# Building the mixing matrices of an adaptive feed-forward kernel on batch rows, and placing them by DMA

## Chip, cores and metric

The kernel runs on one core of one Trainium2 chip. The metric is the device time of one execution in microseconds (us). The kernel before takes 172.98 us as the median of three runs (172.44, 172.98 and 173.93).

## What is computed

`x` is 128 samples of 32 rows and 512 columns. For each sample a small network on its condition gives eight attention weights; these blend eight 32x32 matrices into one mixing matrix per sample (`agg_w`) and one bias per row (`agg_b`). The mixed rows go through a linear layer, a low-rank expert branch is added, and `x` is added at the end:

```python
h = gelu(cond @ W0 + b0);  h = gelu(h @ W1 + b1)
att = softmax(h @ W2 + b2)                              # (128, 8)
agg_w = einsum('bk,koi->boi', att, weight[..., 0])      # 128 matrices of 32x32
agg_b = att @ bias_k
y = einsum('boi,bih->boh', agg_w, x) + agg_b[:, :, None]
result = y @ W_base.T + b_base                          # 512 -> 512
ax = y @ A_w.T;  probs = softmax(y @ router_w.T)        # 16 and 8 columns
mixed = einsum('bsr,erq,bse->bsq', ax, cores, probs)
out = x + result + 2.0 * mixed @ B_w.T
```

## The kernel before

Four samples make one tile of 128 rows, so there are 32 tiles, in four groups of eight. Each engine has its instruction stream written out by hand; semaphores join the streams. TensorE's stream is one long sequence: a preparation, and then one step per tile. `mix` (line 410) multiplies the tile's `x` by a 128x128 block-diagonal matrix in `ablk` that holds the four samples' mixing matrices; it runs two tiles ahead of `product` (line 422), the linear layer. `product` is three products per weight chunk, since each operand is split into a high and a low part. The first half of `product` also yields the 24 columns of the low-rank branch and of the router. `core_product`, `tail` and `z_transpose` do the expert branch, one tile behind.

The preparation is what the change touches:

- The condition network (lines 474 to 489) ends in `clog`; ScalarE takes its exponential `cexp`, VectorE divides by the sum.
- The eight matrices are loaded as `kw`, split into high and low (lines 782 and 784), and rearranged on 24 partitions in `kwS` by three DMAs of SyncE (line 278). The attention weights, split likewise and stacked three times (`att3`), are transposed into `attS`.
- 32 products of 24x32 weights against `attS` (line 506), in four rounds of eight, give the mixing matrices with the input row on the partition. ScalarE and VectorE copy them from the accumulators to the block diagonals of `ablk` (lines 621 and 774, four copies per round). Rounds three and four reuse accumulators, and so wait for copies.
- The linear layer's weight `Wb_sb` comes in four chunks on SyncE's queue. Chunk 0 is issued early, chunks 1 to 3 stand behind the waits for `kw_h` and `kw_l` (lines 294 to 301). Each is transposed on TensorE (`transposes_w`, line 466), copied to its high part by ScalarE (`high_w`) and to its low part by VectorE (`low_w`).
- Column sums of the weights, which carry the bias through the linear layer, are made by reductions of VectorE and ScalarE (`sum_w`, line 761, and lines 651 and 658) and turned by one transpose (`column_sums`, line 536) in the step of tile 0.
- `keep_busy` (line 460) is spare transposes on the identity, at places where TensorE would else wait.
- Small rows for the bias (`bias_rows`, line 315; `tail_w`, lines 320 and 327) go by DMA from SyncE's queue.

The loads of `x` share SyncE's queue: tiles 0 to 3 in the preparation, the others as buffers come free; stores too.

Of the kernel before, what the change touches and what calls it, by code (L numbers as in the profile page):

```python
# [11 lines left out]
P = 128  # L32
GROUP = 8

WARM = {"start": 9, "condT": 3, "h1": 2, "h2": 4, "clog": 9, "agg2": 4, "agg3": 4}


def adaln_ffn(nc, x, cond, W0, b0, W1, b1, W2, b2, weight, bias_k, W_base, b_base, A_w, B_w,
# [13 lines left out]
    KW, KB = KC * CH * CH // P, KC * CH // P  # L52
    AC = 8
    STACK = 3 * KC
# [10 lines left out]
    with ExitStack() as ctx:  # L65
# [30 lines left out]
        att = sb("att", [P, KC])  # L96
        att_h = sb("att_h", [P, KC], F32R)
        att3 = sb("att3", [P, 3, KC])
        attS = sb("attS", [STACK, P], F32R)
        kw = sb("kw", [P, KW])  # L100
        kw_h = sb("kw_h", [P, KW], F32R)
        kw_l = sb("kw_l", [P, KW], F32R)
        kb = sb("kb", [P, KB])
        kb_h = sb("kb_h", [P, KB], F32R)
        kb_l = sb("kb_l", [P, KB], F32R)
        kwS = sb("kwS", [STACK, CH + 1, CH], F32R)
# [13 lines left out]
        wsum_parts = sb("wsum_parts", [P, O // P, DC])  # L120
        scrap = sb("scrap", [P, O // P, P])
        scrap_ar = sb("scrap_ar", [SM, D])
        wsum_col = sb("wsum_col", [P, O // P])
        wsum_a = sb("wsum_a", [SM, 1])
        wsum_hl = sb("wsum_hl", [O // P, 2, P], F32R)
# [25 lines left out]
        agg_banks = [pq[:], pm[1][:], pm[0][:], pq[:]]  # L151
        w_banks = [pm[0][:, 0], pm[0][:, 1], pm[1][:, 0], pm[1][:, 1]]
        arT = pz[:, P:P + DC * SM]
        bwT = pm[1][0:R, 1]
        wsumT = pm[1][0:O // P, 0, 0:P]
        wsum_bc = pz[:, 0:SM]
# [13 lines left out]
        def yT_bank(g, j):  # L170
# [11 lines left out]
        rows_back = sem("rows_back")  # L182
        tail_rows = sem("tail_rows")
# [7 lines left out]
        crinv_ok, att_ok, att3_ok, attT_ps, attS_ok = (  # L191
            sem("crinv_ok"), sem("att_ok"), sem("att3_ok"), sem("attT_ps"), sem("attS_ok"))
        kw_h_ok, kw_l_ok, kwS_back = sem("kw_h_ok"), sem("kw_l_ok"), sem("kwS_back")
        kb_h_ok, kb_l_ok, kbS_back = sem("kb_h_ok"), sem("kb_l_ok"), sem("kbS_back")
        aggw_ps, ablk_a, ablk_d = sem("aggw_ps"), sem("ablk_a"), sem("ablk_d")
        aggb_ps, aggb_hl_ok, aggb_col_ok = sem("aggb_ps"), sem("aggb_hl_ok"), sem("aggb_col_ok")
        arT_ps, arT_h_ok, arT_l_ok = sem("arT_ps"), sem("arT_h_ok"), sem("arT_l_ok")
        wT_ps, wT_h_ok, wT_l_ok = sem("wT_ps"), sem("wT_h_ok"), sem("wT_l_ok")
        wsum_parts_ok, wsum_last_ok, wsum_a_ok, wsum_col_ok, wsum_ps = (
            sem("wsum_parts_ok"), sem("wsum_last_ok"), sem("wsum_a_ok"), sem("wsum_col_ok"), sem("wsum_ps"))  # L200
# [15 lines left out]
        final_ok = [sem("final_ok0"), sem("final_ok1")]  # L216

# [54 lines left out]
        def _(sp):  # L272
            def load_wb(k):
                sp.dma_start(Wb_sb[:, :, k * P:(k + 1) * P],
                             W_base[:, k * P:(k + 1) * P].rearrange("(c p) d -> p c d", p=P)).then_inc(ld_wb[k], 16)

            def stack_kw(n, part):
                sp.dma_start(kwS[n * KC:(n + 1) * KC, 0:CH, :].bitcast(F32),  # L278
                             part[:].bitcast(F32)).then_inc(kwS_back, 16)

            def stack_kb(n, part):
                sp.dma_start(kwS[n * KC:(n + 1) * KC, CH, :].bitcast(F32),
                             part[:].bitcast(F32)).then_inc(kbS_back, 16)
# [14 lines left out]
            stack_kw(2, kw_l)  # L298
            load_wb(1)
            load_wb(2)  # L300
            load_wb(3)
            load_x(0, 0)
            load_x(0, 1)

# [603 lines left out]
```

## Time and profile before

| what | value |
|---|---|
| median of three runs | 172.98 us |
| span of the profiled execution | 172.3 us |
| TensorE busy | 163.7 us, 95% of the span |
| VectorE, ScalarE, GpSimd busy | 104.7, 62.8 and 20.4 us |
| chain that ended last | 90% TensorE |
| bytes moved | 18.51 MB, mean 107 GB/s |

The profile lists, for one execution, each engine's busy time, the chain of work that ended last, the costliest groups of instructions and the DMA issues. The span runs from the first to the last instruction; the measured time has some more around it. PE is TensorE's matrix products, DVE VectorE, ACT ScalarE, POOL GpSimd, and SPq SyncE's queue, which issues DMAs. TensorE is busy nearly all the time after the preparation, so that a change in the preparation moves the end by as much as it moves the start of the steady steps.

### The profile page before, as it was taken

The numbers are of one execution on the slowest core, as the hardware profiler recorded it, in microseconds if no ns is written. First come the engines' busy times: TensorE is split into PE (matmuls) and PEld (weight loads), VectorE is DVE, ScalarE is ACT, GpSimd is POOL, SyncE is SP. The second block draws the span as 40 slices with busy tenths as digits, with TensorE's granted clock in tenths as the row PEclk, the third lists the DMA queues.
The fourth block names the chain that finished last, engine by engine and source line by source line (L and its number), as shares of the span: only waits on it lengthen the run. The fifth ranks groups of instructions, "written<-read, shape, count | busy, mean of one in ns | idle before, by whom it ended". The sixth has DMA issues, their size and how long they took to land.

```text
span 172.3 us, 3809 instructions
## 1 busy us (share of the span) xinstructions
PE 163.7 (95%) x1320; PEld 159.4 (93%) x1320; DVE 104.7 (61%) x301; ACT 62.8 (36%) x199; POOL 20.4 (12%) x55
## 2 busy tenths in 40 slices
PE   6829999999999999999999999999999999999992
PEld 6717799999999999999999999999999999999991
DVE  4746436766666666666666666665656566665673
ACT  3615845533333333333333333333333333333320
POOL 7980000100000000000000000000000000000000
PEclk9985559999999999999999999999999999999999
DMA  2387000463433323333242333333333331111113
GB/s 54 82 215 237 0 0 17 156 215 124 122 122 121 126 95 114 106 116 122 78 152 102 118 111 122 122 122 122 122 122 122 122 122 61 65 61 61 68 56 127
DMA packets 13660, 18.51 MB, mean 107 GB/s; under 512 B 2823, under 2 KB 5539, under 8 KB 13645
## 3 DMA queue, kind: packets, MB, share of 16 engines
q1 hardware_dynamic: 13324, 18.22, 32.2%
q0 software_dynamic: 320, 0.10, 0.4%
q8 instruction: 8, 0.13, 0.3%
q14 instruction: 8, 0.06, 0.1%
HBM read 9.77 MB, written 8.39 MB: 105 GB/s over the span
## 4 chain that ended last, share of the span: by engine, by line
PE 90%; DVE 3%; DMA 2%; SPq 1%; ACT 1%; issue 1%; POOL 0%; DVEq 0%; POOLq 0%
PE pm L433 52%; PE px L418 18%; PE pm L456 4%; PE pz L447 4%; DMA Wb_sb<-in_L_ffn_W_base_dram 2%; PE pz L442 2%; PE pm L469 2%; PE pq L433 1%; PE pq L464 1%; DVE kw_h L782 1%; PE px L464 1%; SPq L278 1%; PE pq L506 1%; PE pm L506 1%; PE pq L418 1%
## 5 line engine op out<-in xcount | busy, mean ns | idle before, releaser
L433 PE MATMUL pm<-WT_h,yT_h 128*128 128x280 f32 (+1 forms) x248 | 76.1, 307 | 0.0
L433 PE MATMUL pm<-WT_l,yT_h 128*128 128x280 f32 (+1 forms) x248 | 70.7, 285 | 0.0
L433 PE MATMUL pm<-WT_h,yT_l 128*128 128x280 f32 (+1 forms) x248 | 70.6, 285 | 0.0
L433 PEld LDWEIGHTS pm<-WT_l,yT_h 128*128 128x128 f32 x248 | 46.9, 189 | 0.0
L433 PEld LDWEIGHTS pm<-WT_h,yT_h 128*128 128x128 f32 x248 | 46.8, 189 | 0.1
L433 PEld LDWEIGHTS pm<-WT_h,yT_l 128*128 128x128 f32 x248 | 46.7, 188 | 0.0
L418 PE MATMUL px<-ablk,x_sb 128*128 (+1 forms) x248 | 35.3, 287 | 0.0
L418 PEld LDWEIGHTS px<-ablk,x_sb 128*128 128x128 f32 x248 | 31.0, 196 | 0.3 <-issue 0.2
L396 POOL CAST tail_s<-bias_rows 3x128 fp32r (+1 forms) x32 | 9.3, 292 | 142.8 <-PE pm L456 124.8
L714 DVE SCALAR_TENSOR_TENSOR small<-wsum_s,aggb_col,pm 128x24 f32<-128x24 f32 x31 | 7.4, 239 | 30.8 <-PE pm L433 30.7
L607 ACT ACTIVATE tail_s<-pz 96x128 fp32r<-96x128 f32 x31 | 8.5, 273 | 46.6 <-PE pz L447 46.6
L752 DVE TENSOR_TENSOR out_sb<-pm,x_sb 128x512 f32<-128x512 f32 x31 | 21.4, 691 | 4.8 <-PE pm L456 2.8
L703 DVE TENSOR_TENSOR yT_l<-px,yT_h 128x512 fp32r<-128x512 f32 (+1 forms) x32 | 21.1, 663 | 1.7 <-ACT yT_h L592 1.7
L602 ACT ACTIVATE zT_h<-pz 128x128 fp32r<-128x128 f32 x31 | 8.6, 277 | 34.9 <-PE pz L442 34.9
L592 ACT ACTIVATE yT_h<-px 128x512 fp32r<-128x512 f32 x31 | 18.5, 597 | 6.8 <-PE px L418 5.2
L726 DVE SCALAR_TENSOR_TENSOR z<-small,rinv,eprob 128x128 f32<-128x128 f32 x32 | 11.3, 352 | 3.3
L456 PE MATMUL pm<-tail_w,tail_s 128*128 128x256 f32 x62 | 12.4, 282 | 0.0
L703 DVE TENSOR_TENSOR zT_l<-pz,zT_h 128x128 fp32r<-128x128 f32 x31 | 9.0, 290 | 4.8 <-ACT zT_h L602 3.2
L703 DVE TENSOR_TENSOR tail_s<-pz,tail_s 16x128 fp32r<-16x128 f32 x31 | 8.8, 284 | 3.2 <-ACT tail_s L607 1.0
L597 ACT ACTIVATE eprob<-small,nmax 128x8 f32<-128x8 f32 x32 | 9.6, 300 | 3.0 <-DVE nmax L718 1.3
L456 PEld LDWEIGHTS pm<-tail_w,tail_s 128*128 128x128 f32 x62 | 9.5, 189 | 0.1
L442 PE MATMUL pz<-ident,z 128*128 128x128 f32 x31 | 8.4, 272 | 0.0
(137 smaller groups left out, 158.2 us busy)
## 6 DMA issues: line engine op xcount, KB each, us to landing
x_sb<-in_x_dram SPq DMA_DIRECT2D x32, 256.0 KB, 2.7
out_dram<-out_sb SPq DMA_DIRECT2D x31, 256.0 KB, 2.0
Wb_sb<-in_L_ffn_W_base_dram SPq DMA_DIRECT2D x4, 256.0 KB, 3.6
out_dram<-out_sb SPq DMA_DIRECT2D x2, 128.0 KB, 1.8
W_sb<-in_L_cond_W_dram SPq DMA_DIRECT2D x2, 64.0 KB, 2.1
cond_sb<-in_cond_dram SPq DMA_DIRECT2D x1, 64.0 KB, 1.9
kwS<-kw_h SPq DMA_DIRECT2D x2, 32.0 KB
bias_rows<-aggb_hl SPq DMA_DIRECT2D x3, 16.0 KB, 2.8
```

The lines of the kernel that those rows point to most:

```text
L396: pool.tensor_copy(tail_s[BIAS:BIAS + 3, par, :], bias_rows[BIAS:BIAS + 3, bass.ds(m * P, P)]).then_inc(brow_ok, 1)
L418: last = pe.matmul(yT_bank(g, j)[:, k * P:(k + 1) * P], x_sb[:, j, k * P:(k + 1) * P], moving, start=True, stop=True)
L433: last = pe.matmul(pm_of(g, j)[:, half, 0:COLS[half]], s[:, j % YBUFS, k, :], w[:, k, half, 0:COLS[half]], start=(k == 0 and n == 0), stop ...
L442: pe.transpose(pzT(g, j), z[:].rearrange("p e r -> p (e r)"), ident[:]).then_inc(zT_ps, 1)
L456: pe.matmul(pm_of(g, j)[:, half, 0:OH], tail_s[:, par, :], tail_w[:, half * OH:(half + 1) * OH], start=False, stop=True, skip_group_check= ...
L592: act.activation(yT_h[:, j % YBUFS].rearrange("p c t -> p (c t)"), yT_bank(g, j), ACT.Copy).then_inc(yT_h_ok, 1)
L597: act.activation(eprob[:], small[:, R:SM], ACT.Exp, bias=nmax[:, 0:1], accum_out=esum[:, 0:1]).then_inc(eprob_ok, 1)
L602: act.activation(zT_h[:], pzT(g, j), ACT.Copy).then_inc(zT_h_ok, 1)
L607: act.activation(tail_s[0:BIAS, j % 2, :], pmT(g, j), ACT.Copy).then_inc(mT_h_ok, 1)
L703: return dve.tensor_tensor(out_, whole, high.bitcast(F32), ALU.subtract)
L726: dve.scalar_tensor_tensor(out=z[:], in0=small[:, 0:R].unsqueeze(1).to_broadcast([P, E, R]), scalar=rinv[:, 0:1], in1=eprob[:].unsqueeze(2 ...
L752: dve.tensor_tensor(out_sb[:, j, :].rearrange("p (h o) -> p h o", h=2), pm_of(g, j)[:, :, 0:OH], x_sb[:, j, :].rearrange("p (h o) -> p h o ...
```

## The change

- The eight matrices are loaded as `kw8` on 8 partitions, as they lie in memory. TensorE transposes `cexp` itself (not divided by its sum) to `attT`, and two fp32 products of 512 columns give all mixing matrices with the **sample** on the partition. VectorE copies one half, ScalarE the other, into `agg_sb`, and multiplies by the inverse sum there.
- From `agg_sb` the matrices go to the block diagonals by DMA from SyncE's queue: tiles 0 and 1 by eight DMAs straight from `agg_sb` (`place`), the rest over a scratch `aggd` in device memory: one write of the whole, four DMAs for tiles 2 to 7 (`a_near`), and four for tiles 8 to 31 (`a_far`), each in runs of 32 numbers. `mix` waits for `a_tile`, `a_near` or `a_far`.
- The four chunks of `W_base` are issued at the head of ScalarE's stream. VectorE makes the high part of chunk 0.
- Column sums are 16 products of a matrix of ones with the finished weights, ahead of the first `mix`; the reductions and their buffers go. The transposes of `B_w` and the `low_rank_weights` move ahead of the first `mix` too.
- Of the spare transposes those behind h2, clog, agg2 and agg3 go (21), and eight come ahead of the first `mix`.
- The high and low parts of the bias matrix are made by GpSimd.

```diff
-WARM = {"start": 9, "condT": 3, "h1": 2, "h2": 4, "clog": 9, "agg2": 4, "agg3": 4}
+WARM = {"start": 9, "condT": 3, "h1": 2, "A": 8}
+        aggd = nc.dram_tensor("aggd", (P, CH, CH), F32).ap()
 # SyncE
+            def place(t):
+                for q in range(SPT):
+                    b = t * SPT + q
+                    sp.dma_start(ablk[q * CH:(q + 1) * CH, t, q, :], agg_sb[b:b + 1, :, :]).then_inc(a_tile[t], 16)
+            def place_many(t0, t1, done):
+                for q in range(SPT):
+                    sp.dma_start(ablk[q * CH:(q + 1) * CH, t0:t1, q, :],
+                                 aggd.rearrange("(t s) i o -> s i t o", s=SPT)[q, :, t0:t1, :]).then_inc(done, 16)
...
-            sp.wait_ge(kw_h_ok, 1)
-            stack_kw(0, kw_h)
-            stack_kw(1, kw_h)
-            sp.wait_ge(kw_l_ok, 1)
-            stack_kw(2, kw_l)
-            load_wb(1)
-            load_wb(2)
-            load_wb(3)
...
+            sp.wait_ge(agg_d, 1)
+            sp.wait_ge(agg_a, 1)
+            for t in range(NEAR):
+                place(t)
+            sp.dma_start(aggd, agg_sb[:]).then_inc(aggd_in, 16)
...
+            sp.wait_ge(aggd_in, 16)
+            place_many(NEAR, GROUP, a_near)
...
+            sp.wait_ge(ablk_zero_p, 1)
+            place_many(GROUP, TILES, a_far)
 # TensorE
+                if isinstance(g, int) and t < NEAR:
+                    pe.wait_ge(a_tile[t], 16 * SPT)
+                if is_tile(g, j, NEAR):
+                    pe.wait_ge(a_near, 16 * SPT)
+                if is_tile(g, j, GROUP):
+                    pe.wait_ge(a_far, 16 * SPT)
...
+            pe.wait_ge(cexp_ok, 1)
+            pe.transpose(pz[0:KC, 0:P], cexp[:], ident[:]).then_inc(attT_ps, 1)
             transposes_w(3)
+            pe.wait_ge(ld_kw, 16)
+            pe.wait_ge(attT_ok, 1)
+            for h in range(2):
+                pe.matmul(pq[:, h], attT[:], kw8[:, h * 512:(h + 1) * 512], start=True, stop=True).then_inc(agg_ps, 1)
...
+            transposes_bw()
+            pe.wait_ge(wT_l_ok, DC)
+            pe.wait_ge(arT_l_ok, 1)
+            column_sums()
+            keep_busy(WARM["A"], pm[0][:, 0])
             mix(0, 0)
+            pe.wait_ge(agg_a, 1)
             mix(0, 1)
 # ScalarE, at its head
+            for k in range(DC):
+                act.dma_start(Wb_sb[:, :, k * P:(k + 1) * P],
+                              W_base[:, k * P:(k + 1) * P].rearrange("(c p) d -> p c d", p=P)).then_inc(ld_wb[k], 16)
...
+            act.activation(agg_sb[:, :, CH // 2:CH].rearrange("p i o -> p o i"),
+                           pq[:, 1].rearrange("p (o i) -> p o i", i=CH), ACT.Copy,
+                           scale=crinv[:, 0:1]).then_inc(agg_a, 1)
```

How the streams stand before and after, at the places the prediction speaks of. TensorE's stream before, from the last round of mixing matrices to the first `mix` (L506 the rounds, L469 the transposes of the weight's chunks, L515 those of the low-rank and router rows, L418 `mix`):

```order
L506 MATMUL pq<-attS,kwS 32x128 [waits ablk_a]
L506 MATMUL pq<-attS,kwS 32x128 x7
L469 MATMUL pm<-ident,Wb_sb 128x128 [waits ld_wb2,ablk_d]
L469 MATMUL pm<-ident,Wb_sb 128x128 x3
L469 MATMUL pm<-ident,Wb_sb 128x128 [waits ld_wb3]
L469 MATMUL pm<-ident,Wb_sb 128x128 x3
L515 MATMUL pz<-ident,ar_sb 128x24 [waits ld_ar]
L515 MATMUL pz<-ident,ar_sb 128x24 x3
L418 MATMUL px<-ablk,x_sb 128x128 [waits ld_x0,ablk_d,ablk_a]
L418 MATMUL px<-ablk,x_sb 128x128 x3
```

The same stretch of TensorE's stream in the change, in its own line numbers (L443 the weight's transposes, L483 that of `cexp`, L489 the two wide products, L451 the transposes of `B_w`); behind it stand the 16 products of the column sums, the eight spare transposes and the first `mix`:

```order
L483 MATMUL pz<-ident,cexp 8x128 [waits cexp_ok]
L443 MATMUL pm<-ident,Wb_sb 128x128 [waits ld_wb3]
L443 MATMUL pm<-ident,Wb_sb 128x128 x3
L489 MATMUL pq<-kw,attT 128x512 [waits attT_ok,ld_kw]
L489 MATMUL pq<-kw,attT 128x512
L491 MATMUL pz<-kb,attT 128x32 [waits ld_kb]
L494 MATMUL px<-ident,ar_sb 128x24 [waits ld_ar]
L494 MATMUL px<-ident,ar_sb 128x24 x3
L497 MATMUL pz<-ident,aggb_sb 32x128 [waits aggb_ok]
L451 MATMUL pq<-ident,Bw_sb 16x128 [waits ld_bw,agg_d]
L451 MATMUL pq<-ident,Bw_sb 16x128 x3
```

All four chunks of the weight now stand ahead of the mixing matrices, which are two instructions in the source instead of 32, and wait for no copies.

SyncE's queue before, from the rearranging of the eight matrices on:

```order
L278 DMA kwS<-kw_h 8x16x64 [waits kw_h_ok]
L278 DMA kwS<-kw_h 8x16x64
L278 DMA kwS<-kw_l 8x16x64 [waits kw_l_ok]
L274 DMA Wb_sb<-in_L_ffn_W_base_dram 128x4x128 x3
L286 DMA x_sb<-in_x_dram 128x512 x2
```

SyncE's queue in the change, from the first loads of `x` on (L249 `place`, L272 the write of the scratch, L276 the bias rows, L254 `place_many`):

```order
L258 DMA x_sb<-in_x_dram 128x512 x4
L249 DMA ablk<-agg_sb 32x1x32 [waits agg_a,agg_d,ablk_zero_d]
L249 DMA ablk<-agg_sb 32x1x32 x7
L272 DMA aggd<-agg_sb 128x1024
L276 DMA bias_rows<-aggb_hl 1x128x32 [waits aggb_hl_ok]
L276 DMA bias_rows<-aggb_hl 1x128x32 x2
L254 DMA ablk<-aggd 32x6x32 [waits aggd_in]
L254 DMA ablk<-aggd 32x6x32 x3
L283 DMA tail_w<-bb_hl 2x1x512 [waits bb_l_ok,zeros_set]
```

The weight's chunks have left this queue, and the placing stands in it, with the scratch's write between its two parts.

## Rows read from the trace of the kernel before

**Rows 1.** The page's first line: the span.

```profile
span 172.3 us, 3809 instructions
```

**Rows 2.** Stages: start and end, length, each engine's busy time, clock, DMA share, rate.

```profile
core 0: us, PE busy (x) PEld busy (x) DVE busy (x) ACT busy (x) POOL busy (x), PEclk, DMA share, GB/s
...
5.10:11.90 6.80, 3.33 (x25) 2.48 (x23) 4.06 (x13) 3.16 (x7) 5.97 (x12) 1.00 0.50 117
11.90:25.60 13.70, 13.48 (x75) 11.37 (x75) 7.15 (x16) 7.48 (x20) 1.02 (x1) 0.50 0.31 96
...
37.60:42.10 4.50, 4.50 (x40) 4.50 (x40) 2.79 (x9) 1.55 (x6) 0.29 (x1) 1.00 0.43 135
```

**Rows 3.** Chain that ended last, in order of time: start, length, what.

```profile
4.27 2.15 DVE kw_h L782
...
8.63 3.45 DMA Wb_sb<-in_L_ffn_W_base_dram
...
21.60 2.00 PE px L418 x8
23.60 1.71 PE pq L418 x8
...
25.92 1.74 PE pm L433 x12
...
28.10 1.10 PE px L418 x8
...
33.06 0.94 PE px L418 x8
...
37.57 0.94 PE px L418 x8
...
42.05 0.94 PE px L418 x8
```

**Rows 4.** Timeline of TensorE: start, length, engine, line, operation, count; the spare transposes.

```profile
1.55 2.18 PE L464 MATMUL pq<-ident 128*128 128x128 f32 x9 [1.55 <-POOL ident L361]
...
7.55 1.15 PE L464 MATMUL pq<-ident 128*128 128x128 f32 x9
```

**Rows 5.** Stages as in rows 2, for the DMA share and rate.

```profile
1.50:2.00 0.50, 0.45 (x2) 0.45 (x3) 0.50 (x1) 0.50 (x1) 0.29 (x1) 1.00 0.22 68
27.50:29.20 1.70, 1.70 (x16) 1.41 (x14) 0.80 (x4) 0.39 (x2) 0.00 (x0) 1.00 0.19 29
9.80:16.30 6.50, 4.18 (x27) 3.35 (x28) 2.77 (x8) 2.22 (x6) 2.29 (x4) 0.66 0.98 284
```

**Rows 6.** DMA issues: operands, queue, count, KB each, median us from issue to landing.

```profile
out_dram<-out_sb SPq DMA_DIRECT2D x31, 256.0 KB, 2.0
...
bias_rows<-aggb_hl SPq DMA_DIRECT2D x3, 16.0 KB, 2.8
...
kw<-in_L_cond_weight_dram SPq DMA_DIRECT2D x1, 32.0 KB, 1.9
```

**Rows 7.** Timeline of SyncE's queue: start, length, DMAs issued.

```profile
6.43 1.51 SPq L278 DMA_DIRECT2D kwS<-kw_h  x2
...
26.41 1.83 SPq L315 DMA_DIRECT2D bias_rows<-aggb_hl  x3
...
31.97 1.39 SPq L286 DMA_DIRECT2D x_sb<-in_x_dram  x3
35.36 0.35 SPq L341 DMA_DIRECT2D out_dram<-out_sb  x1
```

**Rows 8.** Timeline of ScalarE and VectorE: first work, softmax's end, low and high part.

```profile
5.28 0.37 ACT L630 ACTIVATE h1T<-pz,b_col 128x128 f32<-128x128 f32 x1 [3.04 <-PE pz L481]
...
8.24 0.19 ACT L635 ACTIVATION_READ_ACCUMULATOR cexp<-clog,cnmax 128x1 f32 x1
...
9.22 0.68 DVE L703 TENSOR_TENSOR WT_l<-pm,WT_h 128x512 fp32r<-128x512 f32 x1
...
13.28 0.60 ACT L611 ACTIVATE WT_h<-pm 128x512 fp32r<-128x512 f32 x1 [3.34 <-PE pm L469]
```

More of the change, by code:

```diff
@@ L182, in adaln_ffn @@
         rows_back = sem("rows_back")
+        a_tile = [sem(f"a_tile{t}") for t in range(NEAR)]
+        a_near, a_far, aggd_in = sem("a_near"), sem("a_far"), sem("aggd_in")
         tail_rows = sem("tail_rows")
@@ L289, in _ @@
             sp.dma_start(W0_sb[:], W0).then_inc(ld_w0, 16)
[L290 removed]
             sp.dma_start(W1_sb[:], W1).then_inc(ld_w1, 16)
[L292 to L311 removed]
+            sp.dma_start(kw8[:], weight.rearrange("k o i one -> k (o i one)")).then_inc(ld_kw, 16)
+            for j in range(4):
+                load_x(0, j)
+            sp.wait_ge(ablk_zero_d, 1)
+            sp.wait_ge(agg_d, 1)
[3 more added lines that the diff above has]
+            sp.dma_start(aggd, agg_sb[:]).then_inc(aggd_in, 16)
             sp.wait_ge(aggb_hl_ok, 2)
@@ L328, in _ @@
                              wsum_hl[:, part, :].bitcast(F32)).then_inc(tail_rows, 16)
-            for j in range(5, GROUP):
+            for j in range(4, GROUP):
                 load_x(0, j)
+            sp.wait_ge(ablk_zero_p, 1)
+            place_many(GROUP, TILES, a_far)
             def store(g, j):
@@ L471, in transposes_w, with transposes_bw, column_sums @@
                 last.then_inc(wT_ps, 1)
+            def transposes_bw():
+                pe.wait_ge(ld_bw, 16)
+                for c in range(O // P):
+                    last = pe.transpose(bwT[:, c * P:(c + 1) * P], Bw_sb[:, c, :], ident[:])
+                last.then_inc(bwT_ps, 1)
+            def column_sums():
+                pe.wait_ge(ones_set, 1)
+                for half in range(2):
+                    for k in range(DC):
+                        for n, w in enumerate((WT_h, WT_l)):
+                            last = pe.matmul(wsum[:, half, 0:COLS[half]], ones_r[:], w[:, k, half, 0:COLS[half]],
+                                             start=(k == 0 and n == 0), stop=(k == DC - 1 and n == 1))
+                last.then_inc(wsum_ps, 1)
             pe.wait_ge(ident_ok, 2)
@@ L543, in step @@
                 if first(*r):
+                    pe.wait_ge(wsum_s_ok, 1)
                     pe.wait_ge(wsum_l_ok, 1)
@@ L546, in step @@
                 product(g, j, 0)
-                if first(g, j):
-                    transposes_bw()
                 if first(*r):
@@ L553, in step @@
                 mix(*ahead(g, j, 2))
-                if first(g, j):
-                    column_sums()
                 if first(*r):
@@ L849, in low_rank_weights @@
                 last.then_inc(core_l_ok, 1)
+            low_rank_weights()
+            dve.wait_ge(wsum_h_ok, 1)
+            dve.tensor_copy(wsum_s[:], wsum[:, 0, OH:OH + SM]).then_inc(wsum_s_ok, 1)
+            low(wsum_hl[:, 1, :].rearrange("p (h o) -> p h o", h=2), wsum[0:1, :, 0:OH],
+                wsum_hl[:, 0, :].rearrange("p (h o) -> p h o", h=2)).then_inc(wsum_l_ok, 1)
+            dve.wait_ge(yT_h_ok, 1)
+            for c in (0, DC // 2):
+                low(yT_l[:, 0, c:c + DC // 2].rearrange("p c t -> p (c t)"), px[:, c * P:(c + DC // 2) * P],
+                    yT_h[:, 0, c:c + DC // 2].rearrange("p c t -> p (c t)")).then_inc(y0_l_ok, 1)
+            low_yT(0, 1)
+            dve.wait_ge(wsum_s_ok, 1)
+            dve.wait_ge(aggb_col_ok, SPT)
             def step(g, j):
@@ L857, in step @@
                     low_mT(*r)
-                if first(g, j):
-                    dve.wait_ge(wsum_h_ok, 1)
-                    low(wsum_hl[:, 1, :], wsumT, wsum_hl[:, 0, :]).then_inc(wsum_l_ok, 1)
                 routed(g, j)
@@ L864, in step @@
                 low_yT(*ahead(g, j, 2))
-                if first(g, j):
-                    low_rank_weights()
             def closing(y, a, b):
```

234 lines of the change are left out of this document (61 added, 173 removed).

## The prediction

> **What bounds the kernel now.** I read the stages first, then the chain of waits, then the queues. From tile 2 on, TensorE is busy without a gap and at its full clock (the stage from 37.60 [rows 2]), and in the chain the `mix` products of one tile follow those of the tile before by 4.48 us (42.05 less 37.57) [rows 3]. The change leaves these steps as they are. What it can move is the time at which they start, so I follow one mark: the `mix` of tile 2, which starts at 28.10 us, and the two behind it, at 33.06 and 37.57 [rows 3].
>
> Ahead of that mark, the chain has three parts. The high part of `kw` takes until 6.42 (4.27 + 2.15), since a cast of 64 numbers per partition is slowed to 2.15 us. Only then are the rearranging DMAs issued, and behind them chunk 1 of the weight, which lands at 12.08 (8.63 + 3.45) [rows 3]. From there to 25.6 TensorE is busy 13.48 of 13.70 us, but at the lower of its two clock levels, 1.2 GHz (0.50); the stage before, at 2.4 GHz, held long idle time, 3.33 us busy of 6.80 [rows 2]. At the lower level eight `mix` instructions take 2.00 us instead of 0.94 [rows 3]. The printed clock is 1.00 from the start, but nine spare transposes take 2.18 us at 1.55 and 1.15 us at 7.55 [rows 4], so the engine begins at the low level in truth.
>
> **The change, part by part.** I follow the new chain to the `mix` of tile 2.
>
> *Weights.* With no wait ahead of them, all first loads start at once: 3 x 64 KB, 32 KB, four chunks and four tiles of 256 KB, 2,272 KB or 2.33 MB. With chunks and tiles both under way the engines move 284 GB/s at a share of 0.98, which is saturation, and the first bytes are seen in the half microsecond from 1.50 [rows 5]. From 1.75 on, 2.33 MB take 8.2 us, to 9.95. SyncE's and ScalarE's loads share the engines and end at about the same time; with 0.6 us from the last byte to the report, an estimate between nothing and the 1.9 us in which a load of 32 KB lands altogether [rows 6], the last chunk is there at 10.55. Four transposes (0.5, by nine in 1.15 [rows 4]) end at 11.05. `cexp` is ready at 8.43 [rows 8] and its transpose stands ahead of them, so it is hidden.
>
> The Trainium skill, "DMA: Bandwidth & Descriptors", section "Issuing engines are not separate DMA queues", says the same of two queues: they interleave on the same engines and a second one saves only issue time. If the second queue had its own rate instead, the weight would land some 3 us earlier and the softmax would decide, for a result about 1.5 us lower.
>
> *Mixing matrices.* A `mix` is four fp32 products of 128 columns in 0.94 us at full clock, 2.00 at the low level [rows 3], so 512 columns of one product cost the same. Two cost 1.88 us (4.00 at the low level; nothing in the trace excludes either). I take the full clock, since TensorE has 1.9 us of chunk transposes and the like in the 3 us before. They end at 12.95. ScalarE's copy of the second half is 512 numbers per partition from an accumulator with a strided target, nearest to the high part, 0.60 [rows 8]; VectorE's (0.68) lies beside the second product. With 0.1 for the handover both halves stand at 13.65. I call this T.
>
> *Placing.* Eight DMAs between on-chip buffers: three like them were issued in 1.83 us, 0.61 each; two others took 0.76 each, a store 0.35 [rows 7]. I take 0.61, with bounds of 2.8 and 6.1 for eight: 4.9. Tile 0's fourth is issued at T + 1.8 and lands 2.8 later [rows 6] at 18.25, tile 1's at T + 4.3 + 2.8 = 20.75. The scratch's write is issued at T + 4.9 = 18.55. A store of 256 KB lands in 2.0 us [rows 6]; 512 KB need up to 0.9 more (256 KB at 284 GB/s): 2.0 to 2.9, I take 2.75, to 21.3. The three bias DMAs fit into this wait. Then four loads at 0.46 (three in 1.39 [rows 7]): the last at 22.7, landing 1.9 to 2.8 later [rows 6], I take 2.3, at 25.0. These runs are of 128 B, as the three bias DMAs' are: 384 such runs used a share of 0.19 of 1.70 us [rows 5], 0.32 us per engine for 24 runs, 13.5 ns each. The four loads bring 48 runs per engine, 0.65 us, spread over their issues. Tile 2 is mixed at 25.1 instead of 28.10: **3.0 us**.
>
> The Trainium skill's same page, section "Specifications", speaks against such runs: below 512 B a transfer loses the line rate to read-modify-write. The bias rows show only 13.5 ns per run, so that here the loss would lie hidden in the issues; what short runs read from device memory cost, no row shows.
>
> *TensorE's own way there.* From T: two high parts (0.60 each), two low parts behind them (0.68 each) and two small ones bring the weights to about 16.0. Sixteen column-sum products at 0.145 (twelve in 1.74 [rows 3]) end at 18.3, eight spare transposes at 19.3, `mix` of tile 0 at 20.3, of tile 1 (after 20.75) at 21.7, the first half of `product` (1.74) at 23.4. That is 1.7 us ahead of 25.1, which covers the column sums, the transposes of `B_w` and the low-rank weights; were it gone, these would count in full.
>
> *After the mark.* Before, two intervals were 4.96 and 4.51 us [rows 3], with waits for the low-rank weights. They are ready early now, so both come to 4.48: **0.5 us**. The bias rows land before 24.5, and the last rows of `tail_w`, four issues later, at about 28, before the tail of tile 0 wants them after the next `mix` (29 and later). Loads of tiles 4 to 7 follow by 27.5. The far part (192 runs per engine, 2.6 us) is issued by about 30 and has until the `mix` of tile 8, about 52. SyncE's first store comes after 32. GpSimd's two small operations on the bias replace VectorE's and are over long before SyncE reaches the bias rows. ScalarE's four issues (0.35 to 0.76 each [rows 7], 1.4 to 3.0 us) stand where it was idle for 3.04 us, until the first product released it at 5.28 [rows 8].
>
> **The sum.** 3.0 + 0.5 = 3.5 us. The profiled span is 172.3 us [rows 1]; 168.8 after. The median of the runs shown, 172.98, lies 0.7 above this span, and I keep that: **169.5 us**.
>
> **Rivals.**
>
> *A clock that is low from 12 us on, as before.* For it: the stage from 11.90 was at 0.50 although busy [rows 2]. Against it: what came before the fall was the wait for chunk 1, to 12.08 [rows 3], which goes. Then T is 15.8, near parts land at 27.2; but column sums, spare transposes (0.24 each) and the two `mix` (2.00 each) bring the first `product` to about 27 and the mark to 28.6. With the 0.5 behind it, 173.0 us.
>
> *A clock that falls in the new wait ahead of tile 2.* TensorE is idle from 23.4 to 25.1 and partly before, which is the kind of stretch after which it fell before. If it falls, each microsecond at the low level costs half of it. Before, the return came 4 us after the full-size `mix` products began at 21.60 (25.6): 4 us cost 2.0, for 171.5. If it lasted 13.7 us as before, 6.85, for 176.3. It decides the sign from 7 us of low clock on: this is the rival that ends slower.
>
> *Placing that is issued more slowly.* At 0.76 each and landings at their longest, the mark comes 1.2 + 0.5 later: 171.2. Against: 32 short runs each, fewer than the bias rows have.
>
> *Short runs that cost like long ones.* At 284 GB/s a run of 2 KB takes 115 ns on one of 16 engines. At this price 48 runs take 5.5 us instead of 0.65: the mark falls to 30.0, and the time to 174.4. It decides from about 90 ns per run on. This would be the Trainium skill's rule on short transfers at its worst. The row at 13.5 ns speaks against it.
>
> **How the numbers follow.** The forecast has 0.56, low clock from 12 us 0.13, a fall in the new wait 0.15, slow issue 0.09, dear runs 0.07. The forecast alone lies between 167.2 (weights as early as the softmax, stores' issue times) and 171.0. To hold 8 in 10, the range reaches from 167.2 to 173.1, which leaves out the longer low clock, the dear runs and the earliest cases. Faster by over 1% (below 171.25; about what a measurement of this kernel can tell from no change): nearly all of the forecast and a third of the late cases, 0.68. Within 1%: 0.24. Slower: the long low clock and part of the dear runs, 0.08.
>
> **What would show it.** The last weight chunk landing by 10 to 11 us; both wide products in 1.9 us ending near 13; eight placing issues of about 0.6 each; the `mix` of tile 2 near 25 with a wait for the near DMAs ahead of it, the next ones 4.5 us apart; PEclk at 1.00 from 5 us on. A PEclk of 0.50 after 12, a `mix` of tile 8 that waits, or a near part that lands more than 3 us after its issue would each prove a step wrong.

## The result: 2% slower, and the profile after

The changed kernel takes 176.41 us as the median of four runs (176.56, 176.26, 175.50 and 178.83), the kernel before 172.71 in the same comparison. The ratio is 1.0214, with a 95% interval of 1.0158 to 1.0269. The forecast was 169.5 us and faster, so it was wrong in size and in sign. The ratios here and below leave out executions that took over 1.5% more than the fastest of their kernel; the medians do not.

The page's first line and the stages of the kernel after (start and end, length, busy time of each engine, clock, DMA share, GB/s), to set beside [rows 1, 2]:

```profile
span 174.6 us, 3725 instructions
...
core 0: us, PE busy (x) PEld busy (x) DVE busy (x) ACT busy (x) POOL busy (x), PEclk, DMA share, GB/s
1.50:5.10 3.60, 3.55 (x15) 3.02 (x16) 1.84 (x2) 1.49 (x2) 3.38 (x7) 1.00 0.82 237
5.10:10.00 4.90, 1.93 (x12) 1.43 (x11) 0.69 (x1) 1.28 (x3) 4.90 (x9) 0.89 0.90 281
10.00:15.00 5.00, 5.00 (x17) 3.54 (x18) 1.87 (x6) 1.73 (x4) 2.25 (x4) 0.50 0.12 41
15.00:20.00 5.00, 3.69 (x15) 1.95 (x13) 2.94 (x7) 3.20 (x6) 0.47 (x2) 0.50 0.01 1
...
25.00:30.00 5.00, 4.39 (x31) 3.97 (x29) 1.90 (x5) 1.19 (x2) 0.58 (x2) 0.90 0.31 69
```

From 5.1 to 10 us the DMA engines are nearly full (0.90, 281 GB/s) and TensorE is busy for only 1.93 of 4.90 us. Then it works at the lower of its two clock levels, 1.2 GHz, until about 26 us. Before, the low level began at 11.9 [rows 2].

The chain that ended last (start, length, what), to set beside [rows 3]:

```profile
2.96 6.57 DMA W_sb<-in_L_cond_W_dram
...
9.58 0.58 PE pz L479 x2
10.16 1.80 PE pm L443 x8
...
12.18 0.85 PE pm L443 x4
13.03 3.72 PE pq L489 x4
16.77 1.13 ACT agg_sb L595
...
23.10 3.90 DMA aggd<-agg_sb
...
28.36 1.72 DMA ablk<-aggd
...
30.22 1.13 PE px L393 x8
...
34.66 0.94 PE px L393 x8
...
39.15 0.94 PE px L393 x8
...
43.65 0.94 PE px L393 x8
```

The chain no longer starts at `kw_h`. It starts at `W2`, a load of 4 KB for the last layer of the condition network, issued by GpSimd at 2.96 and followed by the `clog` product (L479) only at 9.58. (The second bias was as late: ScalarE waited for it until 9.07, and its `h2T`, which the same product needs, ended at 9.44.) Behind it come the transposes of the weight's chunks (L443), the two wide products (L489), ScalarE's copy, the placing, and the `mix` of tile 2 at **30.22** instead of 28.10. This is the mark that the prediction followed. The steps behind it are 4.44, 4.49 and 4.50 us apart.

DMA issues of the kernel after (operands, queue, count, KB each, median us from issue to landing), to set beside [rows 6]:

```profile
b_col<-in_L_cond_b_dram POOLq DMA_DIRECT2D x2, 0.5 KB, 5.8
...
W_sb<-in_L_cond_W_dram POOLq DMA_DIRECT2D x1, 4.0 KB, 6.6
```

The same view of the kernel before has 2.7 us for the two `b_col` loads and 3.3 for the 4 KB one:

```profile
b_col<-in_L_cond_b_dram POOLq DMA_DIRECT2D x2, 0.5 KB, 2.7
...
W_sb<-in_L_cond_W_dram POOLq DMA_DIRECT2D x1, 4.0 KB, 3.3
```

SyncE's queue after (start, length, what is issued), against [rows 7]; the write of the scratch is issued between the two, at 23.10:

```profile
18.00 5.06 SPq L249 DMA_DIRECT2D ablk<-agg_sb  x8
...
27.01 1.79 SPq L254 DMA_DIRECT2D ablk<-aggd  x4
```

And the places where ScalarE and VectorE waited or took longer than forecast, against [rows 8] (in brackets the idle time before, and what ended it):

```profile
6.80 0.37 ACT L586 ACTIVATE h1T<-pz,b_col 128x128 f32<-128x128 f32 x1 [2.37 <-DMA b_col<-in_L_cond_b_dram]
...
10.75 0.30 ACT L591 ACTIVATE cexp<-clog,cnmax 128x8 f32<-128x8 f32 x1
16.77 1.12 ACT L595 ACTIVATE agg_sb<-pq,crinv 128x512 f32<-128x512 f32 x1 [5.03 <-PE pq L489]
15.07 1.08 DVE L728 TENSOR_SCALAR agg_sb<-pq,crinv 128x512 f32<-128x512 f32 x1 [1.92 <-PE pq L489]
```

### The profile page after: what moved, and what is told of

Read it like the earlier page. It is cut to its first block, busy times and chain, and to the rows that moved or that the text cites. A ratio compares the mean times of both kernels' runs of the same rounds, so it can differ in the third digit from the quotient of the medians.

```text
span 174.6 us, 3725 instructions
## 1 busy us (share of the span) xinstructions
PE 164.7 (94%) x1293; PEld 159.6 (91%) x1293; DVE 99.1 (57%) x283; ACT 57.7 (33%) x176; POOL 21.1 (12%) x58
## 4 chain that ended last, share of the span: by engine, by line
PE 84%; DMA 7%; SPq 3%; POOL 1%; issue 1%; DVE 1%; ACT 1%; DVEq 0%; POOLq 0%
PE pm L407 52%; PE px L393 16%; PE pm L430 4%; PE pz L421 4%; DMA W_sb<-in_L_cond_W_dram 4%; SPq L249 3%; DMA aggd<-agg_sb 2%; PE pq L489 2%; PE pz L416 2%; PE pm L443 2%; PE pq L407 1%; DMA ablk<-aggd 1%; SPq L254 1%; ACT agg_sb L595 1%; POOL b_col L326 0%
## 5 line engine op out<-in xcount | busy, mean ns | idle before, releaser
L393 PE MATMUL px<-ablk,x_sb 128*128 (+1 forms) x248 | 34.6, 283 | 0.6 <-DMA ablk<-aggd 0.6
```

The costliest lines, as they stand in the source:

```text
L393: last = pe.matmul(yT_bank(g, j)[:, k * P:(k + 1) * P], x_sb[:, j, k * P:(k + 1) * P], moving, start=True, stop=True)
```

## The experiments

Three theories could explain the loss. **Theory 1**: the small loads of the condition network come late, because all large loads now start at the same time; this delays the wide products, and TensorE's idle time lets its clock fall. **Theory 2**: the clock falls since the spare transposes behind h2 and clog were taken out; the late loads alone would cost little. **Theory 3**: the new way of the mixing matrices (products, copies, DMAs) is itself longer than the on-chip way, whatever comes ahead of it. Each ratio below is against runs of the kernel before on the same chip.

### The small loads first

```diff
 # SyncE, ahead of the matrices and x (taken from GpSimd)
+            sp.dma_start(b0_col[:], b0.unsqueeze(1)).then_inc(ld_b0, 16)
             sp.dma_start(W1_sb[:], W1).then_inc(ld_w1, 16)
+            sp.dma_start(b1_col[:], b1.unsqueeze(1)).then_inc(ld_b1, 16)
+            sp.dma_start(W2_sb[:], W2).then_inc(ld_w2, 16)
+            sp.dma_start(b2_bc[:], b2.unsqueeze(0).to_broadcast([P, KC])).then_inc(ld_b2, 16)
```

> The changed kernel, with the four small loads of the condition network (b0, b1, W2, b2) issued from SyncE's queue, in front of the loads of the matrices and of x, instead of from GpSimd's. In the changed kernel they land 5.1 to 6.6 us after their issue (2.7 to 3.3 before), h1's activation waits until 6.80 and clog's product until 9.58 us. Theory 1 (the bulk loads hold the small loads back, and the late condition network costs both its delay and the clock): clog's product at about 7, TensorE stays at 2.4 GHz, the two wide products take about 1.9 instead of 3.7 us and end by 13.5, the mix of tile 2 moves from 30.2 to about 26, time about 4 us under the changed kernel's, 172. Rival 2 (the low clock comes from the holes in TensorE's stream, whatever the small loads do): clog at 7, but the wide products still at 3.7 us, mix of tile 2 at about 28, time about 174.5. Rival 3 (placing by DMA sets the end, not what is ahead of it): mix of tile 2 at 30 as before, time unchanged.

Measured: 173.33 us (ten runs), ratio 1.0033 [0.9991, 1.0075]. Its chain of waits:

```profile
2.14 4.85 DMA W_sb<-in_L_cond_W_dram
7.04 0.79 PE pz L475 x2
...
9.01 1.75 PE pm L443 x8
...
11.33 1.96 PE pq L489 x4
...
26.89 1.13 PE px L393 x8
```

The order and the queue of a few issues give back 3 us of the 3.7 that the change cost. `h1T` starts at 5.42 instead of 6.80, the wide products at 11.33 instead of 13.03, and they run at 2.4 GHz (1.96 us for both). The `mix` of tile 2 starts at 26.89. Now `W1` (64 KB, issued at 2.14, behind one small load) is the last to come: competition has moved to another load, not gone. PEclk still falls, at 14.0, and comes back at 20.8.

Two things in this trace need care. The small loads are issued no earlier than in the change (`W2` at 3.09 instead of 2.96). What differs is their queue, and that the loads of `x` start later, at 4.46 instead of 2.56:

```profile
4.46 1.78 SPq L258 DMA_DIRECT2D x_sb<-in_x_dram  x4
```

No run parts the two. Over all versions with the four early chunks, `h1T` starts at 5.37 to 6.35 us with the small loads on SyncE's queue and at 6.09 to 8.49 with them on GpSimd's. And PEclk is printed at 1.00 up to 14.0, but the eight transposes at 9.01 took 1.75 us, as long as in the change at the low level (1.80). As in [rows 4], the durations show a low level that the printed clock does not; the engine came to its full level only just ahead of the wide products.

### More spare transposes

```diff
-WARM = {"start": 9, "condT": 3, "h1": 2, "A": 8}
+WARM = {"start": 9, "condT": 3, "h1": 12, "w0": 12, "A": 8}
 # TensorE, behind the transposes of chunk 0
+            keep_busy(WARM["w0"])
```

> The changed kernel with 12 spare transposes instead of 2 behind h1's product and 12 new ones behind the transposes of the weight's first chunk, where TensorE waits for the late activations; small loads as they are. Theory 1: the condition network stays late (clog's product at 9.6), the clock stays at 2.4 GHz, the wide products take 1.9 us: mix of tile 2 at about 28, time 2 us under the changed kernel's. Rival 2 (the clock is all): the same mark and time, and then the first experiment, without spare transposes, should gain little. Rival 3 (placing): no gain.

Measured: 176.83 us (four runs), ratio 1.0181 [1.0057, 1.0306]. PEclk fell at 9.5 all the same, but it was back at 1.00 from 13 us, in time for the wide products (1.97 us). The time did not fall:

```profile
1.71 6.75 DMA b_col<-in_L_cond_b_dram
8.49 0.38 ACT h1T L587
...
10.11 2.56 PE pq L438 x12
12.67 0.23 PE pz L480 x2
...
14.59 1.97 PE pq L490 x4
...
30.14 1.13 PE px L393 x8
```

Here the first bias (512 B) was followed by `h1T` only at 8.49, and the second dozen of spare transposes, 2.56 us at the low level, stood in TensorE's stream ahead of the `clog` product. The 1.8 us that the products gained were used up ahead of them. So the low clock has a price of its own, 1.8 us at the products, but the second dozen of spare transposes cost 2.56 us where they stand. Theory 2 cannot be the whole: the version above has no more spare transposes than the change, and its products ran at the full level.

### The kernel before, with W alone on ScalarE's queue

```diff
 # before: the four chunks leave SyncE's queue
-            load_wb(0)
...
-            load_wb(1)
-            load_wb(2)
-            load_wb(3)
 # ScalarE, at its head
+            for k in range(DC):
+                act.dma_start(Wb_sb[:, :, k * P:(k + 1) * P],
+                              W_base[:, k * P:(k + 1) * P].rearrange("(c p) d -> p c d", p=P)).then_inc(ld_wb[k], 16)
```

> The kernel before with one part of the change alone: the four chunks of W issued at the head of ScalarE's stream. Theory 1: here too the bulk loads hold GpSimd's small loads back, clog's product moves from 6.86 to about 8.5 or later, and the rounds of mixing matrices no longer wait for chunk 1 at 12.1 but for the weights' copies; time within 1 us of the kernel before. If small loads are not held back by W (but by x, which starts late here): clog at 6.9, mixing matrices start about 1.5 us earlier, time 1 to 2 us under the kernel before.

Measured: **169.09 us** (four runs), ratio 0.9792 [0.9706, 0.9878]. This beats both kernels, by one part of the change alone. The `clog` product starts at 8.56 instead of 6.86, so that here too the small loads are late, as theory 1 has it; that this would eat up the gain was expected wrongly. The chain of waits and a stage of it:

```profile
2.13 4.74 DMA W_sb<-in_L_cond_W_dram
...
11.59 0.64 PE pq L498 x8
...
21.68 1.13 PE px L410 x8
...
10.00:15.00 5.00, 4.99 (x54) 4.13 (x52) 4.82 (x15) 3.88 (x10) 2.17 (x3) 1.00 0.37 113
```

The wait for the weight's chunk 1, 8.63 to 12.08 before [rows 3], is gone, PEclk is printed at 1.00 throughout (the durations show the full level from about 10 us on), and the `mix` of tile 2 starts at 21.68 instead of 28.10. Theory 3 gets a first number here: the four rounds of 32 small products start at 11.59, and the mark follows 10.1 us later. With the small loads first, the change starts its wide products earlier, at 11.33, and the mark follows 15.6 us later, with PEclk at 0.50 for 6.8 of them.

A second form has the four chunks behind ScalarE's first table load:

```diff
             act.activation(gelu_one[:], one[:], ACT.Gelu)
+            for k in range(DC):
+                act.dma_start(Wb_sb[:, :, k * P:(k + 1) * P],
+                              W_base[:, k * P:(k + 1) * P].rearrange("(c p) d -> p c d", p=P)).then_inc(ld_wb[k], 16)
```

> The kernel before with the four chunks of W on ScalarE's queue, issued 1.5 us later than in e3_before_w_act: behind the activation on one column that loads the table, not ahead of it. There b0 landed 4.6 us after its issue (6.39) and clog's product ran at 8.56. Theory 1 (bulk loads that start first hold the small ones back): with W later, b0 and W1 land by 5.5, clog's product at 7.0 to 7.8, mix of tile 2 at about 20.7 instead of 21.7, time about 1 us under e3's. Rival (whoever is first, W's bytes share the engines in the same stretch): clog at 8.5 again, W a microsecond later too, time equal to e3's or up to 1 us above it.

Measured: 169.65 us (five runs), ratio 0.9795 [0.9701, 0.9888], the same as at ScalarE's head. The profiled execution took 174.55, the four others 167.95 to 169.93. In the profiled one the 4 KB of `W2` were late, and the clock fell early:

```profile
2.95 6.20 DMA W_sb<-in_L_cond_W_dram
...
5.10:10.00 4.90, 1.79 (x11) 1.49 (x11) 1.12 (x4) 2.02 (x3) 4.84 (x10) 0.79 0.72 148
```

This is the picture of the changed kernel, in a kernel without its mixing matrices: 1.79 us of work in the 4.90 in the stage in which the clock fell (0.79). The late load and the fall go with the early bulk, and not with the new products; nor with the spare transposes, which are all there. (It is the slowest of the five; of the others only times, spans and mean clocks are known: 0.974 to 0.995, against 0.948.)

With the small loads moved to SyncE's queue as well:

```diff
 # the form above, and on SyncE's queue, taken from GpSimd
+            sp.dma_start(b0_col[:], b0.unsqueeze(1)).then_inc(ld_b0, 16)
...
+            sp.dma_start(b2_bc[:], b2.unsqueeze(0).to_broadcast([P, KC])).then_inc(ld_b2, 16)
```

> As e5_before_w_gelu, and the four small loads issued from SyncE's queue among the first matrices instead of from GpSimd's. Theory 1: b0 lands by 4.5, the condition network runs as in the kernel before (clog's product at about 6.9), unless W1, issued 0.9 us later here, becomes the last: mix of tile 2 at about 20, time 1 to 2 us under e3_before_w_act. Rival: W1 lands at 6.9 as in e1_small_first and e3, then clog at 8.4 and no gain over e5.

Measured: 171.40 us (four runs, 169.42 to 172.90), ratio 0.9872 [0.9764, 0.9981]. Nothing more was gained: `W1`, now behind the first bias, landed so late (issued at 2.61, its product at 7.51) that the softmax was no earlier. Against the change with the small loads first (173.33), this kernel differs mainly in the way of the mixing matrices; it is 1.9 us faster. The intervals of the two ratios do not meet, but only just (0.9981 and 0.9991).

### Is it the bulk of x, or W alone?

```diff
 # SyncE, in the changed kernel
+            sp.wait_ge(ld_w2, 16)
             for j in range(4):
                 load_x(0, j)
```

> The change with one wait more: SyncE's loads of x for tiles 0 to 3 (1 MB) are held until GpSimd's load of W2 has landed. W stays at ScalarE's head, the small loads stay on GpSimd's queue. If it is the bulk that starts all at once which makes the small loads late, taking half of it away brings b_col and W2 to below 4.5 us instead of 5.1 to 6.6, h1T to about 5.7 (6.80), the clog product to about 8.6 (9.58), the wide products to 11.0 or earlier (13.0), and the time to 172.5 to 174.0. If it is the four chunks of W on ScalarE's queue alone, the small loads still land after 5 us and the time stays at 175.5 to 176.5.

Measured: 174.70 us (11 runs), ratio 1.0116 [1.0077, 1.0155]: faster than the change, but by less than theory 1 wanted, and its profiled execution, which is the slowest (177.25) and need not stand for the others, shows a reason:

```profile
1.72 5.27 DMA b_col<-in_L_cond_b_dram
7.01 0.38 ACT h1T L587
...
7.64 1.81 SPq L258 DMA_DIRECT2D x_sb<-in_x_dram  x4
```

`x` was not issued until 7.64, and yet the 512 B of the first bias, issued at 1.72, released `h1T` at 7.01 only. So my form of theory 1, that it needs all the bulk at once, falls: the four chunks of W on ScalarE's queue make the small loads late by themselves (in the kernel before with W on that queue, `h1T` starts at 6.39 too, against 5.28). With `x` out of the way the later ones came sooner, `W2` 4.7 us behind its issue instead of 6.6.

### The placing

The change with the small loads first, four spare transposes each behind h1 and behind chunk 0, and the scratch written ahead of the eight DMAs of tiles 0 and 1:

```diff
+            sp.dma_start(aggd, agg_sb[:]).then_inc(aggd_in, 16)
             for t in range(NEAR):
                 place(t)
-            sp.dma_start(aggd, agg_sb[:]).then_inc(aggd_in, 16)
```

> The changed kernel with the small loads ahead on SyncE's queue, four spare transposes at each of two places of the condition network, and the write of the scratch issued ahead of the eight placing DMAs instead of behind them. Theory 1 with the placing chain as read in the trace (write lands 3.9 us after its issue, near loads issued at 0.45 each and landing 1.7 later): both halves of the matrices at about 13.5, write landed at 18, near parts at about 23, and TensorE's own way (column sums, spare transposes, two mixes, half a product) then sets the mark at 23 to 24: time 6 us under the changed kernel's, 170. Rival 3 (short runs or SyncE's issues set the pace whatever comes ahead): mark later than 26, time above 172.

Measured: 172.13 us (ten runs), ratio 0.9966 [0.9931, 1.0002]. The write now lands under the eight issues, but the near loads are stuck behind these and the three bias rows: they are issued from 22.07, one of them takes 1.54 us, and the mark moves by 0.1 only, to 26.77, where 23 to 24 had been expected. The wait had moved into the queue.

With the near loads ahead of the bias rows:

```diff
+            sp.wait_ge(aggd_in, 16)
+            place_many(NEAR, GROUP, a_near)
             sp.wait_ge(aggb_hl_ok, 2)
```

> As e4_both, with the four loads of tiles 2 to 7 issued ahead of the three bias rows on SyncE's queue. In e4 the scratch had been written long before (issued at 14.7), but the near loads stood behind eight placing DMAs and three bias rows and were issued from 22.07 to 24.8; the mix of tile 2 waited from 25.2 to 26.77. If SyncE's issues are what the near parts wait for: issued from 20.2, landed by 24, the wait goes, mix of tile 2 at about 25.3 (end of the first half product of tile 0), time 1.5 us under e4's. If the bytes or the scratch's write are what is waited for: mark at 26.5 or later, no gain.

Measured: 171.61 us (ten runs), ratio 0.9932 [0.9890, 0.9973]. The `mix` of tile 2 no longer waits for a DMA; the chain is TensorE's own work:

```profile
16.30 3.91 PE pm L460 x16
20.21 1.71 PE pm L438 x8
...
26.06 0.89 PE px L393 x8
```

The column sums take 3.91 us and the eight spare transposes 1.71, both at the low level (0.50 from 15 to 20 us).

To see TensorE's own way without any placing, I left the DMAs of tiles 0 to 7, and TensorE's waits for them, out of the version with the small loads first:

```diff
-            for t in range(NEAR):
-                place(t)
...
-            place_many(NEAR, GROUP, a_near)
```

> As e1_small_first, without the eight placing DMAs of tiles 0 and 1 and without the four of tiles 2 to 7, and without the waits for them: the mixing matrices of tiles 0 to 7 are left out (zeros), all else runs. This takes the price of near placing away. If placing is the last wait: the mix of tile 2 starts right behind the half product, at 25.2 to 25.5 instead of 26.89 in e1, and what remains to the 21.7 of e3_before_w_act is TensorE's own way (column sums and spare transposes at the low clock). If the far DMAs also cost (they start earlier here), the mix of tile 8 waits and the gain is lost again. Time about 1.5 us under e1's, 171.8.

One execution: 175.15 us. The clock fell at 8.04 in this execution, although every stream up to the products is that of the version with the small loads first: `W2`, issued at 3.09, landed 5.51 us later here, against 4.4 there. So that order does not make the small loads safe, and with the same work ahead of them the products can meet either level. The chain from the products on is TensorE's alone:

```profile
12.14 3.72 PE pq L482 x4
...
19.03 3.91 PE pm L453 x16
22.94 1.71 PE pm L431 x8
...
28.79 0.89 PE px L386 x8
```

From the products' end (15.86) to the mark are 12.9 us, with no DMA to wait for. In the changed kernel it is 13.5 (16.75 to 30.22). At the low clock the column sums, the spare transposes and the first two `mix` are thus nearly as long as the whole placing; taking the placing away alone gives back about half a microsecond, by one execution of each. What it would give at the full clock stays open, since the clock fell here before any of it.

Two last versions take work off TensorE's way. The first is that with the near loads first, without the eight spare transposes:

```diff
-            keep_busy(WARM["A"], pm[0][:, 0])
```

> As e7_near_first, without the eight spare transposes ahead of the first mix. If TensorE's own way (column sums, spare transposes, two mix and half a product, at the low clock) is what sets the mix of tile 2 in e7, the mark comes 1.0 to 1.7 us earlier than 26.06 and the time falls to about 170.2. If the near DMAs bind right behind it, the mark comes less than 0.6 us earlier, with a wait on ablk, and the time stays at 171 to 171.6. If the spare transposes were what brings the full clock back in time, it rises later without them and the time does not fall.

> As e10, and the loads of x wait for W2 too (it is on SyncE's own queue here, ahead of them). If the first loads' competition is still worth something once the small loads go first, W's last chunk lands by 8.5 us instead of 10 to 11, the wide products start by 10, T comes at 13 or earlier and the time is 0.5 to 1.5 us below that of e10. If the condition network is what decides the start of the products there, nothing moves by more than 0.4 us.

Measured: 171.17 us (ten runs), ratio 0.9918 [0.9877, 0.9960], and with `x` behind `W2` as well 171.56 us (ten runs), ratio 0.9935 [0.9897, 0.9973]. Neither can be told from the version they start from. In the first, the `mix` of tile 2 waits for the near loads again (0.68 us), so that the time of the spare transposes is not won. In the second, the profile shows what binds then:

```profile
10.97 1.96 PE pq L491 x4
...
21.26 3.36 DMA ablk<-aggd
...
24.75 1.13 PE px L394 x8
```

The near loads are issued behind the write and the eight placing issues (14.19 to 21.7 on SyncE's queue), and the `mix` of tile 2 waits 0.93 us for them, although the products had started at 10.97, earlier than in all but one version. The last of them landed 3.36 us after its issue (3.57 in the first version, 1.7 to 1.9 where the bias rows were issued ahead); what held it is not shown. From 10.97 the mark is 13.8 us away, against 10.1 in the kernel before with W on ScalarE's queue, 3.7 us more. Some 0.5 of this comes back behind the mark, where the old way has waits: the `mix` of tile 4 is 22.7 us behind the products' start, against 19.6 (at 33.70 and at 31.16). So theory 3's number, with the least disturbance that I reached and from one execution of each, is that **the new way of the mixing matrices costs about 3 us more** than the old one. That is nearly what the early weight gains (3.6 us, by the ratio of 0.9792). What the new way costs with TensorE at the full level is not shown: in every version of it PEclk was at 0.50 for 3 us or more on the way from the products to the mark. Put together, the change comes out near the kernel before when its loads are in good order, and 2% behind it when they are not.

| version | time, us | ratio | products start | products end to mark |
|---|---|---|---|---|
| forecast | 169.5 | | 11.05 | 12.15 |
| the change | 176.41 | 1.021 | 13.03 | 13.47 |
| small loads first | 173.33 | 1.003 | 11.33 | 13.60 |
| more spare transposes | 176.83 | 1.018 | 14.59 | 13.58 |
| scratch first | 172.13 | 0.997 | 11.45 | 13.36 |
| near loads first | 171.61 | 0.993 | 10.74 | 12.93 |
| no spare ahead of `mix` | 171.17 | 0.992 | 12.72 | 12.04 |
| and `x` later | 171.56 | 0.994 | 10.97 | 11.82 |
| the change, `x` later | 174.70 | 1.012 | 11.56 | 13.85 |
| before, W on ScalarE's queue | 169.09 | 0.979 | (rounds 11.59) | (mark 21.68) |

The last two columns come from one profiled execution each, the times from all runs of a version, which is why the rows don't follow one another exactly. In two rows, that without the spare transposes ahead of `mix` and the last but one, this execution is the slowest of its version.

## Why the prediction was wrong

*Weights: right on the bytes, wrong on who shares them.* The forecast had the last of 2.33 MB arrive at 9.95. The stages show 237 GB/s over 3.60 us and 281 over 4.90, together 2.23 MB by 10.0. The Trainium skill, "DMA: Bandwidth & Descriptors", section "Issuing engines are not separate DMA queues", says that the queues interleave on the same engines; the trace agrees: the queues together moved 281 GB/s at a share of 0.90, against 284 at 0.98 before [rows 5]. But I used this for the large loads alone. The step that failed is "`cexp` is ready at 8.43 [rows 8] and its transpose stands ahead of them, so it is hidden". The time was taken from the trace of before, where the small loads met little traffic. After, they landed 5.8 and 6.6 us behind their issue instead of 2.7 and 3.3, `cexp` came at 10.75 instead of 8.03, and the `clog` product, which stands ahead of chunks 1 and 2 in TensorE's stream, held up their transposes too. The products started at 13.03 instead of 11.05: **2.0 us**. About 1.1 of this is the low clock already (an estimate: the twelve transposes of chunks 1 to 3 took 1.80 and 0.85 us, and at nine in 1.15 [rows 4] they would take 1.5).

That page's section "Queues, rings and completion order" says that an engine takes turns between its queues, a packet at a time. From this I would expect that a small load on a queue of its own loses little to the bulk. The rows do not bear that out here: the two loads of 512 B took 4.8 to 6.7 us (their median in each version) on GpSimd's queue beside the four chunks, and 4.1 to 5.1 on SyncE's.

*Mixing matrices: right at a clock that was not there.* I took the full level, since TensorE would have work ahead of the products. The late loads took that work away: 1.93 us busy in 4.90, and PEclk fell at 8.9. That the fall came of the late loads is argued from this order and from the return of the full level with the small loads first; the version without near placing, the same up to its products, shows that the level can fall there too. Both products took 3.72 us instead of 1.88: **1.8 us**. At the full level they took 1.92 to 1.97 in five of the versions, so the size was right and the condition wrong. The term for the copies was mis-sized: 1.08 and 1.12 us with the strided target, where I had taken 0.60 and 0.68 from the nearest rows: **0.5 us**. T came at 17.95 instead of 13.65.

*Placing: right in sum, with two errors that cancel in part.* Eight issues took 5.06 us (forecast 4.9). The write landed 3.9 us after its issue (2.75). The four near loads landed after 1.8 (2.3), and their 128 B runs were not dear: the rule on short transfers of the Trainium skill's "DMA: Bandwidth & Descriptors", section "Specifications", which I had named as a rival, did not show in these landings. From T to the mark it was 12.3 us, forecast 11.45: **0.8 us**.

*TensorE's own way: the cover was gone.* The forecast had it 1.7 us ahead of the near DMAs. At the low clock the sixteen column sums took 3.7 us instead of 2.3, the spare transposes 1.7 instead of 1.0, and the first half of `product` ended at about 29.6, so that the mark waited only 0.57 us for the DMA, and without that wait could have been earlier by no more.

*After the mark: right.* Steps of 4.44, 4.49 and 4.50 us gave back the 0.5, and the mark's loss of 2.1 against before was 1.6 at the `mix` of tile 5 (43.65 against 42.05). The far part did not make tile 8 wait.

*The sum.* 2.0 + 1.8 + 0.5 + 0.8 make the 5.1 us by which the mark came late. A further 0.6 went into the steady steps: from 43.65 to 160.47 is 4.493 us a tile, against 4.468 before (42.05 to 158.22). Also the base was off by 1.1: the time lies 1.8 to 2.1 us above the span in every execution since, not 0.7, and the profiled execution of before (span 172.3, mean clock 0.960) was itself one of its longer ones, with spans of 169.1 to 172.7 at mean clocks of 0.977 to 0.958 in the others. 169.5 + 5.1 + 0.6 + 1.1 = 176.3.

*The rivals.* The nearest in mechanism was a clock that is low from 12 us on, at 173.0. The other clock rival, at its longest, names 176.3, almost the time measured; that is luck, since it has the clock fall at about 23 us, in the wait for the near loads. In truth it fell at 8.9, and for a cause that I had not looked at: the wait that took the place of the one removed stood in the condition network, not in the placing. The numbers to see it were in the trace of before: `W2`, issued at 2.95, landed 3.3 us later at 6.25, which left 0.6 us until the `clog` product at 6.86, and the change lets the engines move 270 GB/s in just that time (2.95 to 6.25), against 107 before.

What stays open: why the steady steps are 0.025 us longer after. They are 4.49 to 4.50 us in every version of the change; in the kernel before with W on ScalarE's queue they are 4.48 on average, and 4.47 with the small loads moved as well, so that they follow neither the early weight nor the column sums alone. They have grown inside `product`: from 60 to 150 us its products with a low part take 287 ns on average, against 284 and 285 before. Why is not shown.

## What to carry to other kernels

Moving a large load to the front moves every small load that shares its time: list the latency-bound chain that runs meanwhile, and cost its loads at full engines, not at their time in the old trace. A clock that falls in the new wait then multiplies the loss (here 1.8 us at two products), so a step costed at the full level needs its price at the low level beside it as long as the stage ahead has a wait. Judge the level by durations, not by the printed clock alone. And when a change has several parts, price each alone: here one part alone gave 2%, and the whole lost 2%.

## What the runs showed of the hardware

- Small loads beside four early chunks of 256 KB: two loads of 0.5 KB landed after 4.8 to 6.7 us on GpSimd's queue and 4.1 to 5.1 on SyncE's (their median in each version), 4 KB (`W2`) after 4.6 to 6.6 and 4.4 to 5.5, against 2.7 and 3.3 in the kernel before. Which of them comes last changes from version to version.
- TensorE's clock differs between executions of one kernel: in the second form of W on ScalarE's queue the mean granted clock ran from 0.948 to 0.995 and the span from 172.7 to 166.1 us. Two kernels with the same streams up to the wide products came to them at either level (1.96 and 3.72 us for both).
- A printed PEclk of 1.00 can stand beside durations of the low level: with the small loads first, four transposes at 7.83 took 0.85 us and four at 10.87 took 0.44, both at 1.00.
- Copies of 512 numbers per partition from an accumulator took 1.08 us on VectorE and 1.12 on ScalarE with a strided target, against 0.6 to 0.7 for the weight's parts with a plain one; the stride was not tried alone.
- A write of 512 KB from on-chip memory to device memory took 3.9 to 4.1 us to land when issued behind the eight placing DMAs, 2.7 ahead of them, and 3.6 with none at all, so that the placing DMAs ahead of it account for little of the difference; what does is not shown.
